# A 3x3 convolution pair on TensorE: products over two input columns and a separate product for the third

**Profiler page.** The page is one execution under the profiler, slowest core; times in us unless marked ns, Lnnn a source line. Parts: engine busy times, 40 slices in busy tenths (PEclk is TensorE's granted clock), DMA queues, the critical chain, the costliest instruction groups (busy, mean ns, idle before and its releaser), DMA issues.

```text
span 4947.4 us, 93511 instructions
## 1 busy us (share of the span) xinstructions
PE 4873.3 (99%) x35600; PEld 1494.1 (30%) x35600; DVE 2166.1 (44%) x3211; ACT 3498.9 (71%) x4226; POOL 3252.5 (66%) x1540
## 2 busy tenths in 40 slices
PE   5999999999999999999999999999999999999999
PEld 1233333333333333333333323333333333233332
DVE  3444444444444444444444444444444444444444
ACT  3677777777777777777777777777777777777776
POOL 6666666666766666666666666666666666666662
PEclk9999999999999999999999999999999999999999
DMA  8888888888888888878888888888888888888885
GB/s 170 182 187 191 187 193 185 192 186 191 186 191 186 191 187 191 189 189 188 190 191 186 194 186 193 187 191 189 190 188 192 186 193 185 192 185 192 185 192 119
DMA packets 505532, 923.39 MB, mean 187 GB/s; under 512 B 65916, under 2 KB 365188, under 8 KB 496388
## 3 DMA queue, kind: packets, MB, share of 16 engines
q1 hardware_dynamic: 505092, 917.41, 83.6%
HBM read 476.13 MB, written 134.25 MB: 123 GB/s over the span
## 4 chain that ended last, share of the span: by engine, by line
PE 97%; DMA 1%; ACT 1%; POOL 0%; issue 0%; SPq 0%; DVE 0%; ACTq 0%; DVEq 0%; POOLq 0%
PE ps_hid L484 39%; PE ps_c L506 38%; PE ps_delta L498 18%; PE ps_mask L517 2%; DMA ru<-in_ru 1%; ACT hid L335 0%; DMA perc<-feat 0%; ACT oskew L355 0%; DMA xs<-in_xs 0%; SPq L227 0%; ACT above L346 0%; POOL pair L289 0%; POOL pair L307 0%; POOL smooth L292 0%; POOL feat L299 0%
## 5 line engine op out<-in xcount | busy, mean ns | idle before, releaser
L335 ACT ACTIVATE hid<-ps_hid,bias 128x1024 f32<-128x1024 f32 x2048 | 2171.8, 1111 | 1046.4 <-PE ps_hid L484 1046.4
L484 PE MATMUL ps_hid<-perc,wa 48*128 48x512 f32 x8192 | 2040.7, 616 | 41.5 <-DMA perc<-feat 36.8
L432 DVE SCALAR_TENSOR_TENSOR skew<-ps_mask,x 64x512 f32<-64x512 f32 (+2 forms) x1152 | 715.2, 630 | 1649.0 <-PE ps_mask L517 1641.9
L299 POOL TENSOR_TENSOR feat<-smooth 128x1024 f32<-128x1024 f32 x256 | 524.9, 2050 | 1155.8 <-DMA perc<-feat 1155.7
L484 PEld LDWEIGHTS ps_hid<-perc,wa 48*128 48x128 f32 x8192 | 706.9, 186 | 1380.5 <-issue 1377.6
L498 PE MATMUL ps_delta<-hid,w 128*32 128x512 f32 x8192 | 979.2, 594 | 10.6 <-ACT hid L335 10.6
L506 PE MATMUL ps_c<-o,g 128*32 128x512 f32 (+2 forms) x4352 | 981.1, 574 | 8.1 <-ACT oskew L355 8.1
L506 PE MATMUL ps_c<-oskew,g 128*32 128x512 f32 (+2 forms) x4360 | 981.7, 573 | 0.5 <-ACT oskew L355 0.5
L506 PE MATMUL ps_c<-skew,g 128*32 128x512 f32 (+2 forms) x4360 | 980.9, 573 | 0.0
L506 PE MATMUL ps_c<-x,g 128*32 128x512 f32 x4096 | 979.6, 599 | 0.0
L289 POOL TENSOR_TENSOR pair<-xs 128x1290 f32<-128x1290 f32 x256 | 633.2, 2474 | 400.6 <-DMA xs<-in_xs 399.8
(11 more groups left out here) (19 smaller groups left out, 1779.4 us busy)
## 6 DMA issues: line engine op xcount, KB each, us to landing
perc<-feat SPq DMA_DIRECT2D x2048, 128.0 KB, 8.3
xs<-in_xs SPq DMA_DIRECT2D x256, 774.0 KB, 6.3
perc<-in_xk SPq DMA_DIRECT2D x512, 256.0 KB, 8.3
x<-in_xl SPq DMA_DIRECT2D x256, 512.0 KB, 10.5
out<-y SPq DMA_DIRECT2D x256, 512.0 KB, 11.0
alpha<-above SPq DMA_DIRECT2D x1536, 24.4 KB
ru<-in_ru SPq DMA_DIRECT2D x4, 1024.0 KB
g<-in_g SPq DMA_DIRECT2D x1, 448.0 KB
```

What stands on the lines that cost most here:

```text
L299: pool.tensor_tensor(by_parity(b, 0), columns(smooth[:, :, 2:WP]), columns(smooth[:, :, 0:W]), ALU.subtract).then_inc(s_sx, 1)
L335: nc.scalar.activation(hid[:, q % 2, 4 * half:4 * half + 4, 2 * two * WH:2 * (two + 1) * WH] .rearrange("p g (t w) -> p t g w", t=2), ps_h ...
L432: return dve.scalar_tensor_tensor(out=dst, in0=count[lanes, first:last], scalar=0.0, in1=ring(x, here + first, last - first, XRING * TP, l ...
L484: last = nc.tensor.matmul(ps_hid[m % 2][:, n, :], wa[at:at + KROWS, :], perc[at:at + KROWS, slot, two, N * half:N * half + N], start=True, ...
```

**Timings so far.**

| what | value |
|---|---|
| time, median of 3 runs (lowest, highest) | 4950.24 us (4943.72, 4952.6) |
| the profiled execution's own time | 4949.24 us |
| its span in the profile | 4947.4 us |
| TensorE products, busy | 4873.3 us (99%) |
| VectorE (DVE), ScalarE (ACT), GpSimd (POOL), busy | 44%, 71%, 66% |
| DMA queue's packets, share of 16 engines | 83.6%, 505,092 packets |
| chain that ended last, share on PE | 97%: hidden 39%, convolutions 38%, delta 18%, mask 2% |
| mean granted TensorE clock | 0.998 |

**Computes.**

```python
# layer 0
sx, sy = depthwise3x3(x, SOBEL_X), depthwise3x3(x, SOBEL_X.T)
p = concatenate([sx, sy, x], axis=1)                    # 48 channels
h = relu(einsum('bchw,oc->bohw', p, W1) + b1)           # 128 channels
delta = einsum('bchw,oc->bohw', h, W2) + b2             # 16 channels
x = x + delta * (rand_u < 0.5)
alpha = max_pool3x3(x[:, 3])
x = x * (alpha > 0.1)
# layer 1
o = relu(conv3x3(x, w1) + b1_)
out = conv3x3(o, w2) + b2_ + x
```

**Patch.** A convolution's output column takes three input columns, and a lane group holds two of them. `both_columns` multiplies the two that stand in the same position with one 128-row product per quad; `third_column` takes the remaining one with a 64-row product on one row half. The products of the third column of both convolutions are issued together, on eight different (row half, quad) tiles. Lanes are ordered anew so that the image column is the high bit, and the skewed copies are made in four pieces of 32 lanes instead of two of 64. The four W1 chunks are issued one behind the other; half of chunks 0 and 1 is evicted by VectorE. Delta is taken one step later, the lags grow, and the ring of x has ten steps. x is loaded with the zero columns at its sides, so that a lane's block is one contiguous piece.

```diff
-XRING, ARING, SRING, ORING, YRING, PRING = 8, STEPS, 4, 2, 4, 4
+XRING, ARING, SRING, ORING, YRING, PRING = 10, STEPS, 4, 2, 4, 4
 
 LAG_X1 = 1
-LAG_ALPHA = 2
-LAG_MASK = 3
-LAG_C1 = 4
-LAG_C2 = 5
+LAG_ABOVE = 2
+LAG_ALPHA = 3
+LAG_MASK = 5
+LAG_C1 = 6
+LAG_C2 = 7
+SHARED = 2
+
+EARLY0, LATE0, EARLY1, LATE1 = (slice(32 * n, 32 * n + 32) for n in range(4))
...
-                slot = TP * (2 * b % XRING)
-                sp.dma_start(x[:, slot:slot + 2 * TP, 1:1 + WH],
-                             xl_d[val(i, BLOCKS, b)].rearrange("p (t w) -> p t w", t=2 * TP)
-                             ).then_inc(s_xl[b % 2], 16)
+                slot = TP * (2 * val(i, BLOCKS, b) % XRING)
+                sp.dma_start(x[:, slot:slot + 2 * TP, :].rearrange("p t w -> p (t w)"),
+                             xl_d[val(i, BLOCKS, b)]).then_inc(s_xl[b % 2], 16)
...
-                nc.scalar.activation(hid[:, q % 2, 4 * half:4 * half + 4, 2 * two * WH:2 * (two + 1) * WH]
-                                     .rearrange("p g (t w) -> p t g w", t=2),
-                                     ps_hid[m % 2][:].rearrange("p t (g w) -> p t g w", w=WH), ACT.Relu,
-                                     bias=bias[:, BI_HID:BI_HID + 1]).then_inc(s_hev, 1)
+                banks = 1 if m < SHARED else 2
+                nc.scalar.activation(hid[:, q % 2, 4 * half:4 * half + 4, 2 * two * WH:(2 * two + banks) * WH]
+                                     .rearrange("p g (t w) -> p t g w", t=banks),
+                                     ps_hid[m % 2][:, 0:banks].rearrange("p t (g w) -> p t g w", w=WH), ACT.Relu,
+                                     bias=bias[:, BI_HID:BI_HID + 1]).then_inc(s_hev_a, 1)
...
+            def relu(dst, first, last, lanes):
+                src = ps_c1[:].rearrange("p (t w) -> p t w", t=TP)
+                return nc.scalar.activation(dst, src[lanes, first:last], ACT.Relu,
+                                            bias=bias[lanes, BI_C1:BI_C1 + 1])
+
             def conv1_out(i, q):
-                if not there(i, q, NSTEP + 1):
-                    return
-
-                def relu(dst, first, last, lanes):
-                    src = ps_c1[:].rearrange("p (t w) -> p t w", t=TP)
-                    return nc.scalar.activation(dst, src[lanes, first:last], ACT.Relu,
-                                                bias=bias[lanes, BI_C1:BI_C1 + 1])
-
-                lower, upper = slice(0, HALF), slice(HALF, 128)
+                if not there(i, q) or flush(i, q):
+                    return
                 after(act, s_c1, i, STEPS, q + 1)
                 after(act, s_c2, i, STEPS, q - 1)
-                if flush(i, q):
-                    relu(ring(oskew, TP * q, 1, SRING * TP, lower), 0, 1, lower).then_inc(s_o1, 1)
-                    return
                 relu(ring(o1, TP * q, TP, ORING * TP), 0, TP, slice(0, 128))
-                relu(ring(oskew, TP * q, TP, SRING * TP, lower), 0, TP, lower)
-                if q % SRING == SRING - 1:
-                    relu(ring(oskew, TP * q + 1, TP - 1, SRING * TP, upper), 0, TP - 1, upper)
-                    relu(ring(oskew, TP * q + TP, 1, SRING * TP, upper), TP - 1, TP, upper).then_inc(s_o1, 1)
-                else:
-                    relu(ring(oskew, TP * q + 1, TP, SRING * TP, upper), 0, TP, upper).then_inc(s_o1, 1)
+
+            def conv1_skewed(i, q):
+                if not there(i, q, NSTEP + 1):
+                    return
+                after(act, s_c1, i, STEPS, q + 1)
+                after(act, s_c2, i, STEPS, q - 1)
+                count = 1 if flush(i, q) else TP
+                for lanes, other in ((LATE0, LATE1), (LATE1, LATE0)):
+                    last = relu(ring(oskew, TP * q, count, SRING * TP, other), 0, count, lanes)
+                if not flush(i, q):
+                    for lanes, other in ((EARLY0, EARLY1), (EARLY1, EARLY0)):
+                        if q % SRING == SRING - 1:
+                            relu(ring(oskew, TP * q + 1, TP - 1, SRING * TP, other), 0, TP - 1, lanes)
+                            last = relu(ring(oskew, TP * q + TP, 1, SRING * TP, other), TP - 1, TP, lanes)
+                        else:
+                            last = relu(ring(oskew, TP * q + 1, TP, SRING * TP, other), 0, TP, lanes)
+                last.then_inc(s_o1, 1)
 
             def step(i, j):
                 if isinstance(i, int) and i == 0 and j == 0:
                     act.wait_ge(s_const, 80)
                     act.wait_ge(s_zero, 1)
+                conv1_out(i, j - LAG_C2)
                 hidden(i, j, 0)
                 hidden(i, j, 1)
-                exceed(i, j - LAG_X1)
+                conv1_skewed(i, j - LAG_C2)
                 hidden(i, j, 2)
                 hidden(i, j, 3)
-                conv1_out(i, j - LAG_C1)
+                exceed(i, j - LAG_ABOVE)
 
...
+            def hidden(i, q, m):
+
+                if not there(i, q):
+                    return
+                after(dve, s_hmm, i, CHUNKS * STEPS, CHUNKS * q + m + 1)
+                if m == 0:
+                    after(dve, s_dmm, i, STEPS, q - 1)
+                two, half = m // 2, m % 2
+                dve.tensor_scalar(hid[:, q % 2, 4 * half:4 * half + 4, (2 * two + 1) * WH:2 * (two + 1) * WH],
+                                  ps_hid[m % 2][:, 1].rearrange("p (g w) -> p g w", w=WH),
+                                  bias[:, BI_HID:BI_HID + 1], 0.0, ALU.add, ALU.max).then_inc(s_hev_v, 1)
 
...
-                lower, upper = slice(0, HALF), slice(HALF, 128)
-                alive(ring(skew, here, TP, SRING * TP, lower), 0, TP, lower)
-                if q % SRING == SRING - 1:
-                    alive(ring(skew, here + 1, TP - 1, SRING * TP, upper), 0, TP - 1, upper)
-                    alive(ring(skew, here + TP, 1, SRING * TP, upper), TP - 1, TP, upper).then_inc(s_skew, 1)
-                else:
-                    alive(ring(skew, here + 1, TP, SRING * TP, upper), 0, TP, upper).then_inc(s_skew, 1)
+                for lanes, other in ((EARLY0, EARLY1), (EARLY1, EARLY0)):
+                    alive(ring(skew, here, TP, SRING * TP, other), 0, TP, lanes)
+                for lanes, other in ((LATE0, LATE1), (LATE1, LATE0)):
+                    if q % SRING == SRING - 1:
+                        alive(ring(skew, here + 1, TP - 1, SRING * TP, other), 0, TP - 1, lanes)
+                        last = alive(ring(skew, here + TP, 1, SRING * TP, other), TP - 1, TP, lanes)
+                    else:
+                        last = alive(ring(skew, here + 1, TP, SRING * TP, other), 0, TP, lanes)
+                last.then_inc(s_skew, 1)
                 after(dve, s_skew, i, STEPS, q + 1)
-                alive(ring(x, here, TP, XRING * TP), 0, TP, slice(0, 128)).then_inc(s_x2, 1)
+                alive(ring(x, TP * val(i, STEPS, q), TP, XRING * TP), 0, TP, slice(0, 128)).then_inc(s_x2, 1)
...
             def step(i, j):
+                for m in range(SHARED):
+                    hidden(i, j, m)
+                keep_alive(i, j - LAG_MASK)
                 masked_delta(i, j - LAG_X1)
                 make_x1(i, j - LAG_X1)
                 output(i, j - LAG_C2)
-                keep_alive(i, j - LAG_MASK)
...
-                after(pe, s_hev, i, CHUNKS * STEPS, CHUNKS * q + m - 1)
+                after(pe, s_hev_a, i, CHUNKS * STEPS, CHUNKS * q + m - 1)
+                if m >= CHUNKS - SHARED:
+                    after(pe, s_hev_v, i, SHARED * STEPS, SHARED * q + m - 1)
...
+            def both_columns(out, quads, variant, source, first, count, at, start):
+
+                for e in range(2):
+                    quad = quads[e]
+                    last = nc.tensor.matmul(out[32 * quad:32 * quad + 32, at * WH:(at + count) * WH],
+                                            g[:, variant, e, :], source[:, first:first + count, 1:1 + WH],
+                                            start=start, stop=False, tile_position=(0, 32 * quad))
+                return last
+
+            def third_column(out, quads, variant, flip, source, first, count, at, limit):
+
+                for e in range(2):
+                    quad, row = quads[e], HALF * ((1 - e) ^ flip)
+                    last = nc.tensor.matmul(out[32 * quad:32 * quad + 32, at * WH:(at + count) * WH],
+                                            g[row:row + HALF, variant, 2, :],
+                                            source[row:row + HALF, first:first + count, 2 * e:2 * e + WH],
+                                            start=False, stop=at + count == limit, tile_position=(row, 32 * quad))
+                return last
+
+            def conv1_parts(i, q):
+                here, there_ = TP * (val(i, STEPS, q) % XRING), TP * (q % SRING)
+                normal = () if flush(i, q) else ((G1_NORMAL, here, TP, 0),)
+                if flush(i, q):
+                    skewed = ((G1_SKEW_TOP, there_, 1, 0),)
+                elif q % STEPS == 0:
```

(169 more changed lines are left out.)

16 lines of the change are left out of this document (4 added, 12 removed).

**Forecast.** TensorE, 99% busy, was taken to bound the kernel: 512 steps at 8.6 us are 4,403 us, plus a remainder of 93 us and some 15 us for deeper lags, making 4,510 us, range 4,420 to 4,700.

**Effect.** Run time went up by 15.9%.

The changed kernel took 5735.86 us (5726.53 to 5755.27, four runs) beside 4948.44 us for the kernel before on the same chip: a ratio of 1.1595, 95% interval 1.158 to 1.1611. It is 16% slower.

What follows compares the result with a forecast made beforehand.

Steps and rivals of the forecast that it cites:

- The convolution's gain: Both convolutions on TensorE: fewer waves of products, 3.59 us to about 2.7 us, a gain of 0.9 us per step.
- all of the gain as lying on the path: TensorE's step: the 0.9 us saved per step was forecast to shorten the kernel in full.
- the deeper lags: Outside the 512 steps: deeper lags add some 15 us to the old remainder of 93 us.
- the DMA queue as lighter: DMA queue, at 83.6%: fewer, longer packets for x lighten it, though it has fewer microseconds per step.
- The gain on TensorE: TensorE's step, mainly its convolutions: 8.6 us instead of about 9.5, a gain of 0.9 us per step.
- four of four: Convolutions, slower case: the 64-row products run four at a time and give 0.85 us back.
- putting them back to back: Hidden layer: W1 chunks back to back give nothing by themselves; four chunks stay near 3.85 us.
- VectorE's longer chain: VectorE: 4.23 us becomes near 7 us a step; in the slower case it stalls chunk 2 by 0.3 us.
- The case that the prediction named for a slower kernel: Convolutions and VectorE: 0.85 us given back plus a 0.3 us stall, about 5,000 us; chance of slower 0.07.

**Why the prediction was wrong.**

It forecast 4,510 us, a gain of 9%; the kernel took 5,736 us, 16% more than the kernel before. The convolution's gain was sized about right. What failed was the step from a shorter TensorE step to the time of the kernel: the prediction took all of the gain as lying on the path, counted some 15 us at the end for the deeper lags, took the DMA queue as lighter, and gave no cost to transfers that are issued later. Two late transfers cost 1,094 us: with both moved, and every product as it was, the kernel took 4,642 us.

- **The main cause is a load that is issued too late.** The hidden layer's buffer gets its rows of x by a DMA which stands in the queue's program behind the neighbour loads (what the mask counts), and these wait for the threshold on ScalarE (`exceed`). The change moved the threshold from the middle of ScalarE's step (3.19 us into TensorE's step) to its end (7.55 us). With two shorter steps on top, the load's lead, from its issue to the block that wants it, fell from 12.6 to 6.6 us. Such a load lands after 8.2 us (median); in one stalled step, where loads and store went out in one burst, its second half took 11.7 us, and TensorE began the hidden block 0.09 us after it had landed, 5.7 us late. With this load alone placed ahead of the neighbour loads, the kernel took 4,830 us instead of 5,736 (one run); with the store already moved, the same edit brought 923 us (5,565 to 4,642).
- **The late store is a second cause, and moving it brings little.** It was issued 5.8 us before its buffer was wanted, for a landing of 10.9 us. One block sooner, alone, it brought 171 us (5,565 us); on top of the earlier load, 188 us (4,642 us). The chain of waits put 32% of the span on it, since the store landed last; taking that wait away laid bare the wait for the load, and TensorE's idle time for it rose from 288 to 603 us. The two are not independent: with the load alone moved, the store landed after 7.4 us and not 10.9, so part of what that move gained was the store's.
- **Together they account for 1,094 of the 1,226 us above the forecast.** With load and store moved the kernel took 4,642 us; with the queue's wait for the threshold set back by one step, a single constant, 4,645 us, 0.9389 of the kernel before. And the kernel before took 7,340 us (one run) when its own queue was made to wait for a threshold one step later, with its products unchanged.
- **The stall costs more than its idle time.** Between the changed kernel and the one with load and store moved, the span differs by 1,088 us. TensorE's time that isn't busy accounts for 618 of it (773.6 against 155.4); the other 470 us is busy time of the same 35,600 product instructions, 4951.1 us against 4481.3. After 5.6 us without products the hidden layer ran at a granted clock of 0.50, 1.2 GHz, and took 7.6 us instead of 4.0, a wait for VectorE inside it included. The Trainium skill, "TensorE: Matmul & The Clock Gate", section "HAM oscillation — how this bites in real kernels", describes a kernel whose DMA waits return the array to its slow clock again and again. The trace agrees: 0.902 on the mean with the stalls, 0.993 without.
- **The gain on TensorE was right in kind.** The convolutions fell from 3.59 to 2.84 us a step (2.7 forecast): 16 instructions of the eight 64-row products take 1.02 us, as two waves of eight and not four of four. The Trainium skill, "TensorEngine Tiling (Array Packing)", section "Available Configurations", lists eight tiles of 64 x 32; the trace agrees, with products of all four sources starting within 0.04 us.
- **The other terms.** The four W1 chunks take 4.00 us, not 3.85, so putting them back to back brought nothing, as was said. A step is 8.78 us and not 8.6: 512 x 0.18 = 92 us of the 132 us by which 4,642 lies above 4,510; the other 40 were not taken apart. VectorE's longer chain, named as a risk, holds TensorE for 57 us in all (133 waits) with load and store moved. The case that the prediction named for a slower kernel was put at about 5,000 us; its own terms, 1.15 us a step on 4,510, add up to 5,099.
- **The DMA queue did get lighter**, 275,732 packets instead of 505,092, and 3,853 us of the engines' time instead of 4,136 (the queue's share times the span). That isn't the same as being on time. The deadline of each transfer was never worked out, and the case named for a slower kernel rested on the products and VectorE and did not have it in view.

**What to carry to other kernels.**

When steps get shorter or an engine's program is reordered, work out for each DMA when it is issued (what the queue's program waits for ahead of it) and when its data or its buffer is wanted, and compare the lead with the landing time; for a load that lands after some 8 us, a lead of 12.6 us held, and one of 6.6 us cost about 900 us. A transfer placed behind a wait that doesn't concern it inherits that wait, so put what has the nearest deadline ahead of it. The chain of waits names the wait that ended last; where two transfers of one burst are both late, moving them one at a time, and then both, shows what each is worth, and that moving one can make the other land sooner.

**What the runs showed of the hardware.**

The store's landing (512 KB) depended on what had been issued just ahead of it: 10.9 us in the median with the load of x into the hidden layer's buffer ahead of it in the burst, 7.4 us with that load gone from there. With the loads ahead as before but the store issued some 6 us behind the last of them instead of 0.5 us (the queue a step earlier and the store one block sooner), it landed after 5.3 us. That fits transfers still under way that hold it up, and not its place in the queue's program; how much is due to their bytes was not tried. The moved load itself landed after 5.7 us instead of 8.2. The eight 64-row float32 products side by side, two row halves of the array by four quads, were as fast as four 128-row ones: 0.45 us from the first wave to the second, beside 0.43 us.
